# Constant matmuls in TensorE's planned idle time, in a two-layer cross-attention kernel

### What is the reference?

```python
def _L0_xattn_ref(x, context, ...):            # 16 heads of 64, inner width 1024
    h = _ln(x, g1, be1); x = _attn(h, h, Wq1, Wk1, Wv1, Wo1, bo1) + x
    h = _ln(x, g2, be2); x = _attn(h, context, Wq2, Wk2, Wv2, Wo2, bo2) + x
    h = _ln(x, g3, be3); a, gate = split(h @ Wp + bp)
    return a * gelu(gate) @ W2 + b2 + x
def _attn(x, ctx, Wq, Wk, Wv, Wo, bo):
    q, k, v = heads(x @ Wq), heads(ctx @ Wk), heads(ctx @ Wv)
    attn = softmax(einsum('bihd,bjhd->bhij', q, k) * DHEAD ** -0.5)
    return einsum('bhij,bjhd->bihd', attn, v).reshape(b, n, INNER) @ Wo + bo
def linear(x, w, b=None):                       # second layer: every weight quantized
    y = x @ fake_quant_w(w).T
    return y if b is None else y + b
def _L1_xattn_ref(x, context, ...):            # 16 heads of 8, inner width 128
    x = cross_attn(layernorm(x), layernorm(x), ...) + x
    x = cross_attn(layernorm(x), context, ...) + x
    return geglu_ff(layernorm(x), ff1_w, ff1_b, ff2_w, ff2_b) + x
```

### What was edited?

The planner's times of each step (spans) are kept. A new function walks the steps of TensorE in order and, where a step begins more than 0.6 us after the one before it ended, sets a count of constant matmuls ahead of that step: the gap less 0.35 us, divided by 0.16 us. It sets none from the first pv step of the first layer to the last one. Each such matmul multiplies a 128x128 operand by a 128x256 one, both one column of the constant SEL read over and over, and adds into the second half of bank 7, which nothing reads. They are issued ahead of the semaphore waits of the step. Ahead of a step with fillers behind the last sums TensorE also waits until all eight reciprocals of LB are done. One filler is issued before the first step.

```diff
+FILL_FROM, FILL_EDGE, FILL = 0.6, 0.35, 0.16
+def fillers(order, spans):
+    sums = [n for n, s in enumerate(order["PE"]) if s[0] == "pv" and s[1] < 8]
+    end, fill = None, {}
+    for n, s in enumerate(order["PE"]):
+        begin = spans["PE", s][0]
+        if end is not None and begin - end > FILL_FROM and not sums[0] <= n <= sums[-1]:
+            fill[s] = int((begin - end - FILL_EDGE) / FILL)
+        end = spans["PE", s][1]
+    return fill
 def build(nc, ...):
-    order, slot, prior, _ = make_plan()
+    order, slot, prior, spans = make_plan()
+    fill = fillers(order, spans)
 ...
+            def filler(first):
+                pe.matmul(ps[:, NBANK, T:2 * T], SEL[:, 0:1].to_broadcast([D, D]), SEL[:, 0:1].to_broadcast([D, T]),
+                          start=first, stop=True, skip_group_check=True)
             pe.wait_ge(consts, 3)
             pe.wait_ge(zeroed, 1)
+            filler(True)
+            sums_left = len(sums_nth)
             for s in order["PE"]:
                 name, u, i = s
+                sums_left -= s in sums_nth
+                if s in fill and not sums_left:
+                    pe.wait_ge(r_done, 8)
+                for _ in range(fill.get(s, 0)):
+                    filler(False)
                 if ("bank", s) in slot:
                     claim(s)
```

### What does the profiler show before the change?

How to read it: one execution, slowest core, us unless ns; L and a number is a source line. 1 busy time by engine, 2 the same in 40 slices (tenths; PEclk the granted TensorE clock), 3 DMA queues, 4 the chain that set the end, 5 groups by cost and what they waited for, 6 DMA issues and landing times. The chain is left out here.

```text
span 569.4 us, 12590 instructions
## 1 busy us (share of the span) xinstructions
PE 495.4 (87%) x5104; PEld 385.8 (68%) x5104; DVE 324.4 (57%) x485; ACT 297.8 (52%) x394; POOL 244.8 (43%) x315
## 2 busy tenths in 40 slices
PE   0884999999999697989999988899889899998884
PEld 0773866877878576768778868676566565686564
DVE  5789565555484463662664177814675754585532
ACT  3642545454664352545655644466277465736661
POOL 6346889636574699893374833201110101110010
PEclk9979899999999897988999998779598896988898
DMA  8500002012130120300201203000000000000000
GB/s 274 168 2 1 1 17 61 2 27 52 41 75 1 34 43 15 92 9 3 69 8 34 45 3 75 2 1 2 1 1 2 1 1 1 1 11 10 1 2 18
DMA packets 11944, 17.17 MB, mean 30 GB/s; under 512 B 880, under 2 KB 9936, under 8 KB 11888
## 3 DMA queue, kind: packets, MB, share of 16 engines
q1 hardware_dynamic: 11888, 16.37, 10.9%
HBM read 15.71 MB, written 0.66 MB: 29 GB/s over the span
## 5 line engine op out<-in xcount | busy, mean ns | idle before, releaser
L702 ACT ACTIVATE p<-banks 128x1024 f32<-128x1024 f32 x128 | 126.7, 1026 | 72.6 <-PE banks L916 35.9
L586 POOL TENSOR_TENSOR p_sum<-p 128x512 f32<-128x512 f32 x64 | 82.8, 1294 | 48.5 <-PE banks L1050 20.8
L809 DVE TENSOR_REDUCE negmax<-banks 128x4 f32<-128x1024 f32 x64 | 75.3, 1219 | 34.9 <-PE banks L982 34.9
L809 DVE TENSOR_REDUCE negmax_l<-banks 128x4 f32<-128x1024 f32 x64 | 75.5, 1218 | 12.2 <-PE banks L992 12.2
L597 POOL TENSOR_SCALAR var_eps<-bn_mv 128x2 f32<-128x2 f32 x24 | 6.2, 260 | 176.7 <-DVE bn_mv L775 176.1
L1041 PE MATMUL banks<-p,v 128*32 128x256 f32 x1024 | 61.9, 382 | 0.0
L894 PE MATMUL banks<-h_hi,wqkv_hi 128*128 128x256 f32 x176 | 55.6, 316 | 6.8 <-DVE h_lo L788 3.9
L708 ACT ACTIVATE u<-banks 128x512 f32<-128x512 f32 x48 | 28.6, 599 | 59.1 <-PE banks L1041 41.8
L794 DVE TENSOR_TENSOR qk_lo<-banks,qk_hi 128x1024 fp32r<-128x1024 f32 x32 | 39.0, 1221 | 30.0 <-ACT qk_hi L675 30.0
L895 PE MATMUL banks<-h_hi,wqkv_lo 128*128 128x256 f32 x176 | 52.5, 298 | 0.0
L896 PE MATMUL banks<-h_lo,wqkv_hi 128*128 128x256 f32 x176 | 52.3, 297 | 0.0
(11 more groups left out here) (169 smaller groups left out, 1059.2 us busy)
## 6 DMA issues: line engine op xcount, KB each, us to landing
r<-r_scratch SPq DMA_DIRECT2D x16, 512.0 KB, 6.5
wqkv_lo_raw<-in_wq SPq DMA_DIRECT2D x2, 512.0 KB, 7.2
wo<-in_wo SPq DMA_DIRECT2D x2, 512.0 KB, 8.1
wqkv_lo_raw<-in_wk SPq DMA_DIRECT2D x1, 512.0 KB, 5.1
wqkv_lo_raw<-in_wv SPq DMA_DIRECT2D x1, 512.0 KB, 5.9
wp_lo_raw<-in_wp SPq DMA_DIRECT2D x1, 512.0 KB, 13.4
r_scratch<-r_rows SPq DMA_DIRECT2D x32, 4.0 KB
wqkv_lo_raw<-in_ff_t SPq DMA_DIRECT2D x1, 512.0 KB, 3.4
```

Of the source, the lines that this page charges most:

```text
L586: g.tensor_tensor(PS[:, k, :, :], Pr[:, kp, :, 0:T], Pr[:, kp, :, T:2 * T], ALU.add).then_inc(ps_done, 1)
L702: act.activation(Pr[:, k, :, :], pair_of(s), ACT.Exp, scale=float(DH0 if u < 8 else DH1) ** -0.5).then_inc(drained["st"], 1)
L809: v.tensor_reduce(dst.rearrange("p i s -> p s i"), src, AX.X, ALU.max, negate=True).then_inc(drained["smax"], 1)
```

### What were the times without the change?

| measure | value |
|---|---|
| median of 3 runs | 568.88 us (568.84 to 570.18) |
| the profiled execution's own time | 571.18 us |
| its span | 569.4 us |
| mean granted clock of TensorE | 0.913 of full speed |
| PE, busy share of the span | 87% |
| DVE | 57% |
| ACT | 52% |
| POOL | 43% |

### Did it help?

The kernel now needs 1.5% less time.

With the fillers the kernel took 560.41 us (median of 4 runs, 559.01 to 562.56), against 569.21 us before (4 runs, 568.84 to 570.18): a ratio of 0.9846, with a 95% interval of 0.9811 to 0.9881, or 8.8 us less. The profiled execution took 559.01 us, with a span of 557.2 us and a mean granted clock of 0.942 (before: 0.913).

A forecast was written before the change was run, and what follows sets the result against it. The prediction took TensorE as mostly the last to finish in the second layer, at half speed part of the time. Its terms, 5 + 1 + 0.5 - 1 = 5.5 us off 568.9, gave 563.4 us, range 555.5 to 569.5.

The forecast's parts named there:

- 5 us in the second layer: Second layer, 90 us with about 34 us at half speed: a third of the 17 us saved at full speed, 5 us.
- 1 us at the end: Chain at the end: 1 us counted, of 1.5 us in column matmuls and 0.8 us in nine feed-forward matmuls.
- 0.5 us in the opening: Opening: about 4 us at half speed could give 2 us; 0.5 us counted, as VectorE is busy almost throughout.
- 1 us for delays: Where TensorE comes later than planned: what the fillers delay, put at 1 us lost.
- The way to the other side: Clock still falls (gaps under 0.6 us or narrow matmuls), some 60 fillers delay ready work: about 574 us; chance of slower 0.15.

### Why was the prediction right, and which term was too small?

The main cause of the 8.8 us: the work of the fillers keeps TensorE's granted clock up, so that the matmuls behind the idle times run at 2.4 instead of 1.2 GHz. It is shown by one change: with the same 155 matmuls, weight loads and waits, but 2 columns instead of 256 in each, the kernel took 570.49 us, as before the change (569.76 us; ratio 1.0015, 0.9998 to 1.0031), against 560.41 us with full fillers.

The clock also gives the size. As it is 1.00 or 0.50, the time at half speed is 2 x (1 - mean clock) x span: about 99 us before (2 x 0.087 x 569.4) and 65 us after (2 x 0.058 x 557.2) in the profiled executions, not counting the first matmuls, ahead of the first record of the clock. Over the runs of each kernel, by medians:

| fillers | runs | span, us | mean clock | at half speed, us |
|---|---|---|---|---|
| none (before) | 42 | 567.7 | 0.913 | 99 |
| all, 2 columns | 10 | 568.8 | 0.915 | 97 |
| opening alone | 10 | 565.8 | 0.918 | 93 |
| first 39 of the second layer alone | 10 | 567.0 | 0.919 | 92 |
| last 44 of the second layer alone | 12 | 567.0 | 0.915 | 97 |
| later 82 of the second layer alone | 4 | 563.5 | 0.925 | 84 |
| second layer alone | 4 | 561.3 | 0.936 | 72 |
| all | 4 | 558.6 | 0.942 | 65 |

A straight line through these eight medians gives 0.27 us of span for each us at half speed (correlation 0.98). If TensorE were at work through all of this time and everywhere the last to finish, it would be 0.5. So about half of what the clock could give arrives at the end of the kernel.

The prediction added 5 us in the second layer, 1 us at the end and 0.5 us in the opening, and took off 1 us for delays: 5.5 us, against 8.8 measured. The 3.3 us between them are, by the medians, 1.6 us in the opening (8.8 less the 6.7 us of the second layer's fillers alone, where 0.5 was counted), 0.7 us in the second layer and the end, and the 1 us of delays, which was not seen. Its points, one by one:

- **TensorE is the last to finish in the second layer, and from 400 to 490 us some 34 us are at half speed; a third of the 17 us that full speed would save there comes back (5 us), 1 us more at the end.** Right in kind; that the size fits is in part luck. With the second layer's fillers alone, the end included, the kernel took 563.07 us against 569.76 (ratio 0.9886, 0.9835 to 0.9937), 6.7 us less. It came from the stretches ahead of 430 us and from the end; from 430 to 490 us the mean clock stayed at 0.83 and 0.84 and gave almost nothing. In the two profiled executions about 17 us at half speed between 380 and 419 us were gone altogether, and some 6 us of them arrived: not a third everywhere, but most of it in one place.
- **On the chain at the end, about 1 us, out of 1.5 us in column matmuls and 0.8 us in nine feed-forward matmuls at half speed.** Right in size. The trace before has fifteen such feed-forward matmuls, not nine (1.4 us), and the gain came from them alone: the column matmuls still took 3.54 us (3.56 before). From the last norm transpose to the end it took 12.98 us before and 11.83 us with the fillers, also where they stood there alone.
- **In the opening 0.5 us, because VectorE is busy almost throughout.** This is the term that was too small, for two reasons. The 4 us at half speed that it was taken from were more: 6.8 us from 30.6 to 37.4 us (mean clock 0.50), and 4.8 us from 15.4 to 20.2 us that the clock's column does not show, where 23 projection matmuls took 4.84 us and with the fillers 36 took 4.00. And VectorE was busy for only 12.42 of the 15.60 us from 15.0 to 30.6 us; nearly all the rest was waiting for ScalarE's copies of TensorE's projections. With the fillers it was 13.84, VectorE began the reduces of the first scores 1.6 us earlier (25.54 against 27.14 us), and the first exponential came 3.1 us earlier, of which 2.6 to 3.1 us were left at 324 us. By the times the opening is worth 1.7 us alone (568.1 against 569.76 us, ratio 0.9991, 0.9969 to 1.0013, not told from nothing) and 2.7 us on top of the second layer's fillers (563.07 and 560.41 us, in two sets of runs whose intervals overlap).
- **Fillers ahead of work that was ready cost 1 us.** Not contradicted, and not measured apart: the version with 2 columns, with every instruction and wait, was 0.7 us above before, within its uncertainty. Behind about two thirds of the fillers TensorE was idle again before the next step started; the 16 ahead of the last projection took 1.79 us where before there was a wait of 1.80 us. The 13 ahead of the first projection did delay it, by 0.5 us.
- **The way to the other side, that narrow matmuls make the clock fall whatever stands in the gaps.** Half true. With all fillers the clock still fell for about 10 us at 436 us, and TensorE is recorded busy for 29.00 of the 30 us around it. Whether the narrow matmuls cause that fall was not tested. The fillers took away 34 of the 99 us at half speed, not all of them.

What stays open is which of the second layer's fillers bring how much. The first 39 fillers of the second layer alone gave nothing that the times show (569.83 us), the later 82 alone 4.0 us (565.4 us), both together 6.7 us (563.07 us); the intervals of the last two overlap. With the same instructions on TensorE up to 395 us, the clock fell there in the profiled execution of the first 39 alone and not in that of the whole second layer, so that one trace of each does not settle it.

### What carries over to other kernels?

Where the profile shows an engine's granted clock at half behind its waits, and that engine is the last one to finish there, dead work placed in the waits can be worth more than it costs. Here about half of what the clock could give arrived at the end, and the gain lay where other engines waited for TensorE. A planner that already knows the idle times is a good place to put it, as it fills gaps without moving the order of the steps. Test it with the same instructions without their work before believing the cause, and take many runs, since the time then hangs on where the clock falls.

### What did the runs show of the hardware that was not expected?

The clock falls without a long wait. Before, it fell at 399.2 us and stayed at 0.50 for 13.7 us, and in the 10 us ahead of that TensorE was idle for 0.5 us in all; here are the two windows of the kernel before, and one of the kernel with the fillers, where TensorE is recorded busy throughout the fall at 436 us:

```profile
389.20:399.20 10.00, 9.49 (x96) 7.63 (x88) 5.66 (x12) 7.08 (x11) 0.61 (x2) 1.00 0.01 2
399.20:412.90 13.70, 11.76 (x82) 8.04 (x81) 8.97 (x10) 3.25 (x5) 1.24 (x3) 0.50 0.00 1
436.00:446.20 10.20, 10.20 (x67) 6.45 (x71) 4.47 (x11) 5.66 (x9) 1.84 (x4) 0.50 0.00 0
```

In the same kernel before, the fall at 54.5 us stands behind 4.5 us without a matmul:

```profile
50.00:54.50 4.50, 0.00 (x0) 0.00 (x0) 4.09 (x17) 1.02 (x1) 0.98 (x3) 1.00 0.00 0
54.50:61.30 6.80, 5.81 (x46) 5.45 (x46) 2.67 (x6) 2.33 (x3) 6.06 (x9) 0.50 0.00 0
```

The Trainium skill, in "TensorE: Matmul & The Clock Gate", section "Why this matters for your kernels", names long idle gaps between bursts of matmuls as what lowers the clock. That agrees with the fall at 54.5 us and not with the one at 399.2 us. Nearer to it is another section of that page of the Trainium skill, "A second HAM failure mode: psum-queue depth-cycling", by which a kernel with short pauses between groups of matmuls swings between the two clocks; here the pauses ahead of 399.2 us were 0.1 and 0.4 us.

Being recorded as busy does not hold the clock up. With 2 columns in each filler TensorE was recorded busy for 28.49 of the 30 us from 400 us on at a clock of 0.77; with 256 columns it was 28.06 us at 1.00.

The same kernel at the same place may or may not meet the fall. Without a change to it, the kernel before took 565.88 to 571.43 us in 25 runs, and the kernel with only the first 39 fillers of the second layer gave two groups of runs, near 567 and near 570.5 us, told apart by the mean clock (0.921 to 0.924, and 0.916 to 0.919).
